# Six products of values and gates in the experts' first quarter on ScalarE, in parts of 64 columns

## The chip, the cores and the metric

The kernel runs on the 8 cores of one Trainium2 chip, each core on its own share of the tokens. The metric is the time of one execution on the device in microseconds, that of the slowest core. Each core has five engines with a line of instructions of their own: TensorE (PE in the profile, its weight loads PEld), VectorE (DVE), ScalarE (ACT), GpSimd (POOL) and SyncE (SP), which issues the DMA transfers here. They wait for each other through semaphores only; within one engine the written order is the order of execution.

## The reference

One block of a Perceiver: cross attention, linear attention, and a layer with an attention of experts and a feed-forward part. The change lies in the attention of experts (16 heads, 8 experts of which 2 are chosen for each token, 64 values a head):

```python
s = sigmoid(einsum('bsd,hed->bhse', x, Wsel))        # gates, top 2 of 8 kept, the rest zero
gv = s * mask
v = einsum('bsd,bhse,hedp->bhsp', x, gv, Wv)         # values: sum over experts of gate times projection
att = softmax(einsum('bhsp,bhtp->bhst', q, k) / 8)
o = einsum('bhst,bhtp->bhsp', att, v)
out = einsum('bhsp,bhse,hepd->bsd', o, go, Wo)       # go: gates of the output, made in the same way
```

## The kernel before

`perceive` (the two first attentions, up to about 488 us of the trace) is followed by `mixture_attention` (about 490 to 652 us) and `feed_forward`. `mixture_attention` works on two tiles of 128 tokens (OWN = 2) and takes the 16 heads in four quarters q of four heads (QHEADS = 4). A step is one tile in one quarter, u = 2q + t; within it the heads h = 0 to 3 are taken in turn, and n = 4u + h counts all. The first quarter is n = 0 to 7. A fixed order written out by hand in `step` of each engine sets what comes after what.

For each head TensorE projects the tokens to the values of all 8 experts (`project_v`, six matmuls into one of two PSUM banks `vbank`, 512 columns, ordered as 64 values by 8 experts). VectorE multiplies them by the gates (`gate_v`, L1759, into `gated_v`, two buffers) and sums over the experts (L1763, into `v`). TensorE weighs `v` with the turned attention (`sum_v`, L1904, into `obank`). ScalarE copies the result (`copy_o`, L1613), GpSimd spreads it over the experts times the output's gates (`gate_o`, L1545), TensorE turns it (`turn_o`, L1912, into `gbank`), ScalarE rounds it (`round_o`, L1617, `mo_o_hi`), VectorE takes the rest (`split_o`, L1767, `mo_o_lo`), and TensorE multiplies by the output's weights (`project_out`, L1924, 12 matmuls). These stages of successive heads are interleaved: in the step of n, TensorE does `project_v(n)`, `sum_v(n-1)`, `turn_o(n-2)`, `project_out(n-3)`.

Beside this VectorE has, in the first quarter alone, the gates of the other three quarters to work out (`later_gates`, on 384 columns: L1694 reciprocals, L1700 maxima, L1702 `mo_equal`, L1707 `mo_ranked`, L1711, L1715, L1719, L1721), and in each step the softmax: `softmax_front` for the next tile (L1742 row maximum, L1744) and `softmax_back` (L1749 to L1753, `att`), which TensorE turns in the middle of `project_out` of h = 0 (`turn_att`, L1885). In every second step it makes the rotary products for the next queries and keys (`rope_products`, L1735). ScalarE has the exponentials of the softmax (L1604), and rounds the weights for the next quarter (L1429, L1433, L1449), whose rest GpSimd or VectorE takes (L1437, L1442, L1453).

ScalarE's order in the step of n is: exponentials (h = 0) or the copy of the turned attention (h = 1); a rounding of weights, for `wv` after a wait for `v_projected` of n; `copy_o(n-1)`; `round_o(n-2)`. VectorE's is: rotary products; `softmax_back` (h = 0); `gate_v(n)`; `split_o(n-2)`; a part of `later_gates`; further splits; `softmax_front` (h = 3).

Of the kernel before, what the change touches and what calls it, by code (L numbers as in the profile page):

```python
# [10 lines left out]
ALU = mybir.AluOpType  # L11
ACT = mybir.ActivationFunctionType
AX_X = mybir.AxisListType.X

P = 128
# [1326 lines left out]
EXPERTS, MOE_DIM = 8, 64  # L1342
# [11 lines left out]
def mixture_attention(nc, io, g):  # L1354
# [5 lines left out]
    with ExitStack() as ctx:  # L1360
        def sb(name, shape, dt=F32):
            return ctx.enter_context(nc.sbuf_tensor(name, shape, dt))

        def bank(name):
            return ctx.enter_context(nc.psum_tensor(name, [P, 512], F32))

        def sem(name):
            return g.sem(name)
# [17 lines left out]
        gate = sb("mo_gate", [P, QUARTERS, OWN, 2, QHEADS, EXPERTS])  # L1386
# [6 lines left out]
        gated_v = sb("mo_gated_v", [P, 2, EP])  # L1393
# [18 lines left out]
        v_projected, v_gated, v_ready = sem("mo_v_projected"), sem("mo_v_gated"), sem("mo_v_ready")  # L1412
# [18 lines left out]
        def round_wo(act, q, h):  # L1431
            act.wait_ge(wo_loaded[h], 16 * (q + 1))
            nc.scalar.activation(wo_hi[:, h], wo_raw[:, h], ACT.Copy).then_inc(wo_rounded, 1)  # L1433
# [13 lines left out]
        def round_wqk(act, q):  # L1447
            act.wait_ge(wqk_loaded, 16 * (q + 1))
            nc.scalar.activation(wqk_hi[:, :, :, :], wqk_raw[:, :], ACT.Copy).then_inc(wqk_rounded, 1)  # L1449
# [39 lines left out]
        vbank = [bank(f"mo_vbank{i}") for i in range(2)]  # L1489
# [97 lines left out]
        @block.scalar  # L1587
        def _(act):
            def copy_x(w):
                act.wait_ge(xn_transposed, w + 1)  # L1590
                nc.scalar.activation(xnT[:, w], turned_x[w], ACT.Copy).then_inc(xnT_copied, 1)
                nc.scalar.activation(x_hi[:, :, w], turned_x[w].rearrange("p (c t) -> p c t", c=CH), ACT.Copy).then_inc(x_rounded, 1)

            def first_gate_exps():
                act.wait_ge(gate_logits_ready, 1)
                nc.scalar.activation(gate_exp[:, 0].rearrange("p t c -> p (t c)"), first_logits, ACT.Exp, scale=-1.0).then_inc(gate_exps_ready, 1)

            def later_gate_exps(t):
                act.wait_ge(gate_logits_ready, t + 2)
                nc.scalar.activation(gate_exp[:, 1:, t], later_logits[t].rearrange("p (q c) -> p q c", q=QUARTERS - 1), ACT.Exp, scale=-1.0).then_inc(gate_exps_ready, 1)  # L1600

            def exps(u):
                act.wait_ge(shifted_ready, u + 1)
                nc.scalar.activation(exped[:, :, :], shifted[:, :, :], ACT.Exp, scale=MOE_DIM ** -0.5).then_inc(exps_ready, 1)  # L1604

            def copy_attT(u):
                act.wait_ge(att_turned, u + 1)
                nc.scalar.activation(attT[:, :, :], turned_att.rearrange("p (h q) -> p h q", h=QHEADS), ACT.Copy).then_inc(attT_copied, 1)

            def copy_o(u, h):  # L1610
                n = QHEADS * u + h
                act.wait_ge(o_ready, n + 1)
                nc.scalar.activation(o[:, h], obank[:, h * MOE_DIM:(h + 1) * MOE_DIM], ACT.Copy).then_inc(o_copied, 1)  # L1613

            def round_o(n, h):
                act.wait_ge(o_turned, n + 1)
                nc.scalar.activation(o_hi[:, h % 2], gbank[:, :], ACT.Copy).then_inc(o_rounded, 1)  # L1617

            def step(q, t, slot, first, last, final):
                u = OWN * q + t  # L1620
                par = slot % 2
                for h in range(QHEADS):
                    n = QHEADS * u + h
                    if h == 0:
                        exps(u)
                    if h == 1:
                        copy_attT(u)
                    if t == 0 and not first:
                        act.wait_ge(out_done, n - 3)
                        round_wo(act, q, h)  # L1630
                    if t == OWN - 2 and h == 1 and not final:
                        act.wait_ge(qk_projected, u + 2)
                        round_wqk(act, q + 1)
                    if t == OWN - 1 and not final:
                        act.wait_ge(v_projected, n + 1)
                        round_wv(act, q + 1, h)
                    if h == 0 and not first:
                        copy_o(u - 1, QHEADS - 1)
                    if h > 0:
                        copy_o(u, h - 1)  # L1640
                    if not (first and h < 2):
                        round_o(n - 2, h)
                    if final and not last and h == QHEADS - 1:
                        round_ff_biases(act)
                        make_marks(act)
                    if last and h >= 2:
                        round_ff(act, h - 2)

            inverse_deviation_scalar(nc, act, g, rstd_sems)
            nc.scalar.activation(g.warm[:, :], g.ones[:, 0:1], ACT.Exp)  # L1650
            for t in range(OWN):
                copy_x(t)
            first_gate_exps()
            round_wo(act, 0, 0)
            for t in range(OWN):
                later_gate_exps(t)
            for h in range(1, QHEADS):
                round_wo(act, 0, h)
            steps(act, step)
            LAST = QHEADS * QUARTERS * OWN  # L1660
            copy_o(QUARTERS * OWN - 1, QHEADS - 1)
            round_o(LAST - 2, 0)
            round_ff(act, 2)
            round_o(LAST - 1, 1)
            round_ff(act, 3)
            nc.scalar.activation(g.warm[:, :], g.ones[:, 0:1], ACT.Sqrt)

        @block.vector
        def _(dve):
# [85 lines left out]
            def gate_v(u, h):  # L1755
                n, q, t = QHEADS * u + h, u // OWN, u % OWN
                dve.wait_ge(gates_ready, 1 if q == 0 else 2)
                dve.wait_ge(v_projected, n + 1)
                nc.vector.tensor_tensor(gated_v[:, h % 2].rearrange("p (d e) -> p d e", e=EXPERTS),  # L1759
                                        vbank[h % 2][:, :].rearrange("p (d e) -> p d e", e=EXPERTS),  # L1760
                                        gate[:, q, t, 0, h].unsqueeze(1).to_broadcast([P, MOE_DIM, EXPERTS]), ALU.mult).then_inc(v_gated, 1)
                dve.wait_ge(v_gated, n + 1)
                nc.vector.tensor_reduce(v[:, h], gated_v[:, h % 2].rearrange("p (d e) -> p d e", e=EXPERTS), AX_X, ALU.add).then_inc(v_ready, 1)  # L1763

# [598 lines left out]
```

## Time and profile before

| | us |
|---|---|
| median of 3 runs | 679.07 (677.52 to 680.52) |
| the profiled execution | 679.13 |
| its span, slowest core (6) | 677.3 |
| spans of the 8 cores | 673.7 to 677.3 |
| TensorE busy | 624.1 (92%) |
| VectorE busy | 465.8 (69%) |
| ScalarE busy | 403.6 (60%) |
| GpSimd busy | 360.8 (53%) |

The span runs from the first to the last instruction of a core; 1.8 us of the execution lie around it. The shares are means over the whole span; a change in one stage is to be judged by the busy times and the waits of that stage. A busy TensorE is one that has matmuls in work, at whatever clock it is granted.

### The profile page before, as it was taken

How to read it: one execution, taken by the hardware profiler on the slowest of the kernel's cores; microseconds unless marked ns; L12 is line 12 of the kernel's file. 1: busy time of each engine (PE TensorE's matmuls, PEld its weight loads, DVE VectorE, ACT ScalarE, POOL GpSimd, SP SyncE). 2: the span in 40 equal slices, each digit the busy share in tenths (PEclk: the TensorE clock that was granted, in tenths of full speed). 3: DMA queues.
4: the chain of work that ended last, by engine and by line, in shares of the span. 5: the costliest groups of instructions: out<-in, count | busy, mean ns of one | idle time of the engine just before them, and what ended most of it. 6: DMA issues, size and time to landing. Idle time of an engine off the chain costs nothing. (4 is left out here: it accounts for less than half of the span.)

```text
span 677.3 us, 23760 instructions; the slowest of 8 cores (673.7 to 677.3 us)
## 1 busy us (share of the span) xinstructions
PE 624.1 (92%) x9729; PEld 559.5 (83%) x9729; DVE 465.8 (69%) x1011; ACT 403.6 (60%) x902; POOL 360.8 (53%) x564
## 2 busy tenths in 40 slices
PE   3989999999999999999999999998688899999886
PEld 2879899898988989899989898887576778888676
DVE  2565675665666656667667665669688998888766
ACT  2667767767667676676776766654542353535241
POOL 5574564563563645646547464336047577776240
PEclk9999999999999999999999999999897999999899
DMA  6152222322223221222222121000077234331000
GB/s 179 46 127 69 69 74 69 98 76 63 80 51 99 74 68 43 51 67 47 64 47 66 42 60 43 14 9 2 1 204 265 63 126 156 126 126 64 1 1 16
DMA packets 42539, 49.85 MB, mean 74 GB/s; under 512 B 24184, under 2 KB 27964, under 8 KB 42432
## 3 DMA queue, kind: packets, MB, share of 16 engines
q1 hardware_dynamic: 42432, 48.33, 25.6%
q8 instruction: 79, 1.29, 0.8%
q14 instruction: 28, 0.23, 0.1%
HBM read 45.94 MB, written 0.33 MB: 68 GB/s over the span
## 5 line engine op out<-in xcount | busy, mean ns | idle before, releaser
L402 POOL TENSOR_TENSOR xa_ctx_lo<-xa_ctx_ring,xa_ctx_hi 128x516 fp32r<-128x516 f32 x64 | 82.5, 1290 | 94.4 <-ACT xa_ctx_hi L539 94.4
L565 ACT ACTIVATE xa_probs<-xa_score,xa_neg_max 128x257 f32<-128x257 f32 x256 | 102.9, 483 | 32.1 <-DVE xa_neg_max L736 32.1
L731 DVE SCALAR_TENSOR_TENSOR xa_kT_lo<-xa_kbank,xa_bk,xa_kT_hi 128x258 fp32r<-128x258 f32 x128 | 61.6, 482 | 49.5 <-ACT xa_kT_hi L552 46.3
L740 DVE COPY xa_probsT<-xa_ptrans 128x512 f32<-128x512 f32 x63 | 43.5, 691 | 72.0 <-PE xa_ptrans L1080 71.5
L1046 PE MATMUL xa_kbank<-xa_ctx_hi,xa_wk_hi 128*128 128x258 f32 x256 | 79.2, 310 | 6.3 <-issue 2.8
L552 ACT ACTIVATE xa_kT_hi<-xa_kbank,xa_bk 128x258 fp32r<-128x258 f32 x128 | 61.4, 483 | 39.0 <-PE xa_kbank L1046 38.3
L736 DVE TENSOR_REDUCE xa_neg_max<-xa_score 128x2 f32<-128x514 f32 x128 | 82.1, 683 | 0.2 <-PE xa_score L1072 0.2
L1080 PE MATMUL xa_ptrans<-ident,xa_probs 128*128 128x128 f32 x508 | 76.2, 272 | 2.4 <-ACT xa_probsT L569 1.7
L1059 PE MATMUL xa_vbank<-xa_wv_hi,xa_ctx_hi 128*128 128x256 f32 x256 | 77.2, 302 | 0.0
L1046 PE MATMUL xa_kbank<-xa_ctx_hi,xa_wk_lo 128*128 128x258 f32 x256 | 72.9, 285 | 0.0
L1046 PE MATMUL xa_kbank<-xa_ctx_lo,xa_wk_hi 128*128 128x258 f32 x256 | 72.8, 284 | 0.0
L1059 PE MATMUL xa_vbank<-xa_wv_hi,xa_ctx_lo 128*128 128x256 f32 x256 | 71.8, 281 | 0.0
L1059 PE MATMUL xa_vbank<-xa_wv_lo,xa_ctx_hi 128*128 128x256 f32 x256 | 71.7, 280 | 0.0
L558 ACT ACTIVATE xa_v<-xa_vbank 128x512 f32<-128x512 f32 x64 | 38.2, 597 | 43.3 <-PE xa_vbank L1059 43.3
L1080 PEld LDWEIGHTS xa_ptrans<-ident,xa_probs 128*128 128x128 f32 x508 | 58.7, 140 | 2.8 <-ACT xa_probsT L569 1.9
L1545 POOL TENSOR_TENSOR mo_gated_o<-mo_o,mo_gate 128x512 f32<-128x512 f32 x32 | 36.7, 1147 | 42.1 <-ACT mo_o L1613 42.0
L1046 PEld LDWEIGHTS xa_kbank<-xa_ctx_hi,xa_wk_hi 128*128 128x128 f32 x256 | 48.7, 190 | 10.2 <-issue 8.3
L427 POOL TENSOR_TENSOR xa_last_part<-xa_v_last_rows,xa_probs 128x68 f32<-128x68 f32 x64 | 20.2, 315 | 58.3 <-issue 48.1
L1093 PEld LDWEIGHTS xa_vbank<-xa_v,xa_probsT 128*32 128x32 f32 x4096 | 41.8, 110 | 10.1 <-issue 6.0
L1046 PEld LDWEIGHTS xa_kbank<-xa_ctx_lo,xa_wk_hi 128*128 128x128 f32 x256 | 49.1, 192 | 0.0
L1046 PEld LDWEIGHTS xa_kbank<-xa_ctx_hi,xa_wk_lo 128*128 128x128 f32 x256 | 48.9, 191 | 0.0
L1093 PE MATMUL xa_vbank<-xa_v,xa_probsT 128*32 128x17 f32 x4096 | 48.1, 186 | 0.5 <-DVE xa_probsT L957 0.3
(373 smaller groups left out, 1815.6 us busy)
## 6 DMA issues: line engine op xcount, KB each, us to landing
xa_ctx_ring<-in_ctxT SPq DMA_DIRECT2D x64, 258.0 KB, 3.0
mo_wv_raw<-in_mo_wv SPq DMA_DIRECT2D x16, 512.0 KB, 4.3
mo_wo_raw<-in_mo_wo SPq DMA_DIRECT2D x16, 512.0 KB, 4.8
xa_o_rows<-xa_o_part SPq DMA_DIRECT2D x248, 8.0 KB, 1.7
xa_v_last_rows<-v_last_dram SPq DMA_DIRECT2D x64, 34.0 KB
mo_wqk_raw<-in_mo_wqk SPq DMA_DIRECT2D x4, 512.0 KB, 5.0
mo_wv_raw<-in_ff_w SPq DMA_DIRECT2D x4, 512.0 KB, 4.0
x<-in_x SPq DMA_DIRECT2D x14, 128.0 KB, 2.9
```

Source lines behind the costliest of these rows:

```text
L402: nc.gpsimd.tensor_tensor(ctx_lo[:, n % CTX_PARTS], ctx_ring[:, n % BPT], ctx_hi[:, n % CTX_PARTS].bitcast(F32), ALU.subtract).then_inc(ct ...
L552: nc.scalar.activation(kT_hi[:, n % 2, c], kbank[c][:, 0:KEY_COLS], ACT.Identity, bias=bk[:, c:c + 1]).then_inc(k_rounded[c], 1)
L558: nc.scalar.activation(v[:, n % 2, :, :, 0:HEAD_DIM], vbank[:, :].rearrange("p (c h d) -> p c h d", c=CH, h=HEADS), ACT.Copy).then_inc(v_c ...
L565: nc.scalar.activation(probs[:, n % 2, gr], score[:, gr, 0:KEYS], ACT.Exp, bias=neg_max[:, gr:gr + 1]).then_inc(probs_ready, 1)
L731: nc.vector.scalar_tensor_tensor(kT_lo[:, n % 2, c], kbank[c][:, 0:KEY_COLS], bk[:, c:c + 1], kT_hi[:, n % 2, c].bitcast(F32), ALU.add, AL ...
L736: nc.vector.tensor_reduce(neg_max[:, 2 * c:2 * c + 2], score[:, 2 * c:2 * c + 2, 0:KEYS], AX_X, ALU.max, negate=True).then_inc(max_ready, 1)
L740: nc.vector.tensor_copy(probsT[:, 1], ptrans[:, :]).then_inc(pT_copied[1], 1)
L1046: ins = nc.tensor.matmul(kbank[c][:, 0:KEY_COLS], w[:, d, feats], part[:, n % CTX_PARTS, d], start=(k == 0), stop=(k == 5))
L1059: ins = nc.tensor.matmul(vbank[:, c * DIM:(c + 1) * DIM], part[:, n % CTX_PARTS, d, keys], w[:, d], start=(k == 0), stop=(k == 5))
L1080: ins = nc.tensor.transpose(area[:, (2 * kc + gr) * P:(2 * kc + gr + 1) * P], probs[:, n % 2, 2 * c + gr, kc * P:(kc + 1) * P], g.ident[:, :])
L1093: ins = nc.tensor.matmul(heads_out[rows, gr], probsT[:, gr // 2, 2 * kc + gr % 2, rows], v[:, n % 2, kc, GROUP_HEADS * gr + j], start=(kc ...
L1545: nc.gpsimd.tensor_tensor(gated_o[:, h % 2].rearrange("p (e d) -> p e d", e=EXPERTS), o[:, h].unsqueeze(1).to_broadcast([P, EXPERTS, MOE_D ...
```

## The change

For n = 2 to 7 the product of values and gates is taken out of VectorE's `gate_v` and done by ScalarE in a new function `gate_first_v`: for each of the 8 experts one ACTIVATE (Copy) of the 64 columns of that expert, read from `vbank` and written to `gated_v` with a stride of eight words, whose scale is the expert's gate, a column of one number for each of the 128 partitions. It is placed at the end of the head's instructions on ScalarE, behind `copy_o(n-1)` and `round_o(n-2)`. It waits for `v_projected` and, for the buffer, for the sum of n-2. VectorE keeps the sum over the experts, which waits for the eighth part. The heads n = 0 and 1 and the later quarters stay as they were.

```diff
--- before.py
+++ after.py
@@ -1607,6 +1607,15 @@
                 act.wait_ge(att_turned, u + 1)
                 nc.scalar.activation(attT[:, :, :], turned_att.rearrange("p (h q) -> p h q", h=QHEADS), ACT.Copy).then_inc(attT_copied, 1)
 
+            def gate_first_v(n, t, h):
+
+                act.wait_ge(v_projected, n + 1)
+                act.wait_ge(v_ready, n - 1)
+                out, values = (z.rearrange("p (d e) -> p d e", e=EXPERTS) for z in (gated_v[:, h % 2], vbank[h % 2][:, :]))
+                for e in range(EXPERTS):
+                    ins = nc.scalar.activation(out[:, :, e], values[:, :, e], ACT.Copy, scale=gate[:, 0, t, 0, h, e:e + 1])
+                ins.then_inc(v_gated, 1)
+
             def copy_o(u, h):
                 n = QHEADS * u + h
                 act.wait_ge(o_ready, n + 1)
@@ -1640,6 +1649,8 @@
                         copy_o(u, h - 1)
                     if not (first and h < 2):
                         round_o(n - 2, h)
+                    if q == 0 and n >= 2:
+                        gate_first_v(n, t, h)
                     if final and not last and h == QHEADS - 1:
                         round_ff_biases(act)
                         make_marks(act)
@@ -1755,10 +1766,11 @@
             def gate_v(u, h):
                 n, q, t = QHEADS * u + h, u // OWN, u % OWN
                 dve.wait_ge(gates_ready, 1 if q == 0 else 2)
-                dve.wait_ge(v_projected, n + 1)
-                nc.vector.tensor_tensor(gated_v[:, h % 2].rearrange("p (d e) -> p d e", e=EXPERTS),
-                                        vbank[h % 2][:, :].rearrange("p (d e) -> p d e", e=EXPERTS),
-                                        gate[:, q, t, 0, h].unsqueeze(1).to_broadcast([P, MOE_DIM, EXPERTS]), ALU.mult).then_inc(v_gated, 1)
+                if q > 0 or n < 2:
+                    dve.wait_ge(v_projected, n + 1)
+                    nc.vector.tensor_tensor(gated_v[:, h % 2].rearrange("p (d e) -> p d e", e=EXPERTS),
+                                            vbank[h % 2][:, :].rearrange("p (d e) -> p d e", e=EXPERTS),
+                                            gate[:, q, t, 0, h].unsqueeze(1).to_broadcast([P, MOE_DIM, EXPERTS]), ALU.mult).then_inc(v_gated, 1)
                 dve.wait_ge(v_gated, n + 1)
                 nc.vector.tensor_reduce(v[:, h], gated_v[:, h % 2].rearrange("p (d e) -> p d e", e=EXPERTS), AX_X, ALU.add).then_inc(v_ready, 1)
```

ScalarE's line at the places of n = 2, n = 3 and the start of n = 4, before (each row is one instruction: line, operation, what is written and what is read, shape):

```order
L1449 ACTIVATE mo_wqk_hi<-mo_wqk_raw 128x1024
L1613 ACTIVATE mo_o<-mo_obank 128x64 x2
L1617 ACTIVATE mo_o_hi<-mo_gbank 128x512
L1613 ACTIVATE mo_o<-mo_obank 128x64
L1617 ACTIVATE mo_o_hi<-mo_gbank 128x512
L1604 ACTIVATE mo_exped<-mo_shifted 128x128
L1429 ACTIVATE mo_wv_hi<-mo_wv_raw 128x1024
L1613 ACTIVATE mo_o<-mo_obank 128x64
L1617 ACTIVATE mo_o_hi<-mo_gbank 128x512
L1608 ACTIVATE mo_attT<-mo_sbank 128x128
```

and in the changed kernel, where `copy_o` stands on L1622, `round_o` on L1626 and the new parts on L1616:

```order
L1449 ACTIVATE mo_wqk_hi<-mo_wqk_raw 128x1024
L1622 ACTIVATE mo_o<-mo_obank 128x64 x2
L1626 ACTIVATE mo_o_hi<-mo_gbank 128x512
L1616 ACTIVATE mo_gated_v<-mo_vbank,mo_gate 128x64 x8
L1622 ACTIVATE mo_o<-mo_obank 128x64
L1626 ACTIVATE mo_o_hi<-mo_gbank 128x512
L1616 ACTIVATE mo_gated_v<-mo_vbank,mo_gate 128x64 x8
L1604 ACTIVATE mo_exped<-mo_shifted 128x128
L1429 ACTIVATE mo_wv_hi<-mo_wv_raw 128x1024
L1622 ACTIVATE mo_o<-mo_obank 128x64
L1626 ACTIVATE mo_o_hi<-mo_gbank 128x512
L1616 ACTIVATE mo_gated_v<-mo_vbank,mo_gate 128x64 x8
```

Behind each rounding of `mo_o_hi` there are now eight parts; ahead of those of n = 4 stand the exponentials of the softmax, a rounding of weights, a copy and a rounding.

VectorE's line from the first reciprocal of `later_gates` over n = 2 and n = 3, before:

```order
L1694 RECIPROCAL mo_sigmoid<-mo_gate_den 128x128
L1759 TENSOR_TENSOR mo_gated_v<-mo_vbank,mo_gate 128x512
L1763 TENSOR_REDUCE mo_v<-mo_gated_v 128x64
L1767 TENSOR_TENSOR mo_o_lo<-mo_gbank,mo_o_hi 128x512
L1694 RECIPROCAL mo_sigmoid<-mo_gate_den 128x128
L1759 TENSOR_TENSOR mo_gated_v<-mo_vbank,mo_gate 128x512
L1763 TENSOR_REDUCE mo_v<-mo_gated_v 128x64
L1767 TENSOR_TENSOR mo_o_lo<-mo_gbank,mo_o_hi 128x512
L1694 RECIPROCAL mo_sigmoid<-mo_gate_den 128x128
```

and in the changed kernel, where the sum stands on L1775, `split_o` on L1779 and the reciprocal on L1705:

```order
L1705 RECIPROCAL mo_sigmoid<-mo_gate_den 128x128
L1775 TENSOR_REDUCE mo_v<-mo_gated_v 128x64
L1779 TENSOR_TENSOR mo_o_lo<-mo_gbank,mo_o_hi 128x512
L1705 RECIPROCAL mo_sigmoid<-mo_gate_den 128x128
L1775 TENSOR_REDUCE mo_v<-mo_gated_v 128x64
L1779 TENSOR_TENSOR mo_o_lo<-mo_gbank,mo_o_hi 128x512
L1705 RECIPROCAL mo_sigmoid<-mo_gate_den 128x128
```

The two products are gone; the sums and all behind them keep their order. Nothing moves on TensorE, GpSimd and SyncE.

## Rows read from the trace of the kernel before

**Rows 1.** Busy us (and instructions) of each engine in three stretches, with clock, core 6
```profile
core 6: us, PE busy (x) PEld busy (x) DVE busy (x) ACT busy (x) POOL busy (x), PEclk, DMA share, GB/s
506.00:527.00 21.00, 17.37 (x177) 13.51 (x175) 17.96 (x31) 5.43 (x13) 16.35 (x12) 0.84 0.72 240
527.00:548.00 21.00, 17.13 (x197) 14.01 (x196) 20.52 (x34) 7.42 (x15) 9.60 (x10) 1.00 0.17 51
548.00:610.00 62.00, 62.00 (x745) 51.90 (x745) 54.21 (x79) 29.50 (x53) 48.70 (x33) 1.00 0.43 145
```

**Rows 2.** TensorE's waits from 509 to 549 us: total us, times, longest
```profile
PE mo_sbank L1885 <- DVE mo_att L1753: 5.0, 3, 2.9
PE mo_gbank L1912 <- POOL mo_gated_o L1545: 1.2, 2, 0.9
PE mo_qkbank L1854 <- DVE mo_cross L1735: 0.8, 1, 0.8
PE mo_obank L1904 <- DVE mo_v L1763: 0.5, 1, 0.5
```

**Rows 3.** Timeline of VectorE: start, duration in us, what, idle time before it
```profile
514.17 0.69 DVE L1759 TENSOR_TENSOR mo_gated_v<-mo_vbank,mo_gate 128x512 f32<-128x512 f32 x1 [1.25 <-PE mo_vbank L1894]
...
514.90 0.69 DVE L1763 TENSOR_REDUCE mo_v<-mo_gated_v 128x64 f32<-128x512 f32 x1
...
516.15 0.69 DVE L1767 TENSOR_TENSOR mo_o_lo<-mo_gbank,mo_o_hi 128x512 fp32r<-128x512 f32 x1 [0.56 <-ACT mo_o_hi L1617]
...
518.28 0.69 DVE L1763 TENSOR_REDUCE mo_v<-mo_gated_v 128x64 f32<-128x512 f32 x1
...
521.04 1.46 DVE L1702 TENSOR_TENSOR mo_equal<-mo_sigmoid,mo_top 128x384 f32<-128x384 f32 x1
...
522.43 0.28 DVE L1742 TENSOR_REDUCE mo_row_max<-mo_sbank 128x4 f32<-128x128 f32 x1
...
524.87 0.69 DVE L1763 TENSOR_REDUCE mo_v<-mo_gated_v 128x64 f32<-128x512 f32 x1
...
526.08 2.26 DVE L1707 TENSOR_TENSOR mo_ranked<-mo_equal,mo_rank 128x384 f32<-128x384 f32 x1
...
528.96 0.56 DVE L1711 TENSOR_TENSOR mo_first_best<-mo_ranked,mo_top 128x384 f32<-128x384 f32 x1
...
541.48 0.69 DVE L1763 TENSOR_REDUCE mo_v<-mo_gated_v 128x64 f32<-128x512 f32 x1
```

**Rows 4.** Timeline of ScalarE, the same columns
```profile
515.52 0.60 ACT L1617 ACTIVATE mo_o_hi<-mo_gbank 128x512 fp32r<-128x512 f32 x1 [0.79 <-PE mo_gbank L1912]
...
523.07 0.31 ACT L1604 ACTIVATE mo_exped<-mo_shifted 128x128 f32<-128x128 f32 x1 [4.59 <-DVE mo_shifted L1744]
...
524.23 0.20 ACT L1613 ACTIVATE mo_o<-mo_obank 128x64 f32<-128x64 f32 x1
...
524.34 0.59 ACT L1617 ACTIVATE mo_o_hi<-mo_gbank 128x512 fp32r<-128x512 f32 x1
...
539.86 0.60 ACT L1617 ACTIVATE mo_o_hi<-mo_gbank 128x512 fp32r<-128x512 f32 x1 [1.18 <-PE mo_gbank L1912]
```

**Rows 5.** ScalarE, groups by shape (busy us, mean ns), and one row of its timeline
```profile
L518 ACT ACTIVATE xa_oT<-xa_kbank,xa_bv 128x128 f32<-128x128 f32 x30 | 9.6, 380 | 1.5 <-PE xa_kbank L1017 1.4
...
L1613 ACT ACTIVATE mo_o<-mo_obank 128x64 f32<-128x64 f32 x32 | 6.9, 215 | 16.0 <-PE mo_obank L1904 15.9
...
L1608 ACT ACTIVATE mo_attT<-mo_sbank 128x128 f32<-128x128 f32 x8 | 2.2, 278 | 8.6 <-PE mo_sbank L1885 8.6
...
300.47 0.64 ACT L518 ACTIVATE xa_oT<-xa_kbank,xa_bv 128x128 f32<-128x128 f32 x2
```

**Rows 6.** Timeline of TensorE
```profile
517.18 0.66 PE L1912 MATMUL mo_gbank<-ident,mo_gated_o 128*128 128x128 f32 x4
...
547.07 0.33 PE L1885 MATMUL mo_sbank<-ident,mo_att 128*128 128x128 f32 x1 [1.68 <-DVE mo_att L1753]
```

**Rows 7.** Timeline of GpSimd
```profile
521.04 1.05 POOL L1545 TENSOR_TENSOR mo_gated_o<-mo_o,mo_gate 128x512 f32<-128x512 f32 x1
...
525.52 2.40 POOL L1437 TENSOR_TENSOR mo_wv_lo<-mo_wv_raw,mo_wv_hi 128x1024 fp32r<-128x1024 f32 x1
```

## The prediction

> **What bounds the kernel now.** I read the busy times by stretch first. From 506 to 548 us, which holds the first quarter of the experts, TensorE is busy 17.4 and 17.1 of 21 us, while VectorE is busy 20.5 of the second 21; from 548 to 610 TensorE has no idle time in 62 us [rows 1]. So time lost in the first quarter is not won back behind it: TensorE has no slack in which to catch up. Next the waits of TensorE in that quarter: 7.5 us in all, 6.3 of it for VectorE and 1.2 for GpSimd [rows 2]. One of these waits (2.9 us, for the first attention tile) ends at 509.1, before any head that the change touches. That leaves 5.0 - 2.9 + 0.8 + 0.5 = 3.4 us in which TensorE waits for VectorE, the longest the 1.68 us ahead of the turn of `att` at 547.07 [rows 2, 6]. So VectorE, not ScalarE, sets the pace here, and ScalarE idles through most of it (5.4 and 7.4 of 21 us) [rows 1].
>
> **The change part by part.** Heads are counted n = 4u + h; the change moves n = 2 to 7.
>
> What VectorE loses: six products. The one of n=2 starts at 514.17 and the sum behind it at 514.90 [rows 3], so each takes 0.71 to 0.73 us out of VectorE's line; 6 x 0.71 = 4.3 us if nothing else came of it.
>
> What ScalarE gains: 48 ACTIVATEs of 128x64, each with a scale read from a column of `gate`. None like it is in the trace. Its parts are: a plain 128x64 copy from PSUM takes 215 ns; a 128x128 one with a column operand (the bias of L518) takes 380 where one without (L1608) takes 278, so the column adds about 0.10 [rows 5]. That makes 0.315 us for one. Back to back they overlap: two of L518 take 0.64 together, so the second starts 0.26 after the first, 0.12 less than its duration [rows 5]. The pitch is then 0.315 - 0.11 = 0.205, say 0.2, and a block of eight lasts 7 x 0.205 + 0.315 = 1.75 us; with the hand-over to VectorE the sum starts 1.8 us after the block. Bounds: without any cost for the column the pitch is 0.11, as from the copy at 524.23 to the rounding at 524.34 [rows 4]; with no overlap at all it is 0.30 to 0.32. The stride of eight words in input and output is in no row; I take it as free, since the product on VectorE reads the same pattern at 0.68 us for 512 columns, and keep the upper bound for it. The Trainium skill ("ScalarE: Activation LUTs", What ACT_TABLE_LOAD costs) gives 186 ns + 0.833 ns a column, 93 ns more for each pointer operand and an overlap of 93 ns: 0.24 a piece. By that the working below would give +5.0 us instead of +3.5; the rows are for this kernel's own forms and I stay with them.
>
> Where it stands: in ScalarE's line the block comes behind `copy_o` of the head before and `round_o` of n-2, and the latter waits for TensorE to turn o. On VectorE the sum of n now waits for that block, and behind it in line stand `split_o`(n-2), the gate steps, the attention softmax and the rotary products; TensorE waits for each of them. The working:
>
> n=2. `round_o` starts at 515.52 and frees ScalarE 0.48 later (its 0.59 less an overlap of 0.11) [rows 4]. Block 516.0, sum 517.8 instead of 514.90: 2.9 late. `split_o`(0), which before stood idle for its rounding till 516.15, starts at 518.4: 2.3 late [rows 3]. The turn of head 1's o needs that split, ends 0.68 and a hand-over later: 519.1 instead of 517.18, 2.0 late [rows 6].
>
> n=3. That turn feeds the next rounding (0.66 later, 519.85), block 520.3, sum 522.1 instead of 518.28: 3.8 late [rows 3].
>
> Softmax of tile 1. Before, `mo_equal` at 521.04 took 1.46 us where the like operation at 528.96 takes 0.56; it ended with GpSimd's product, which began at 521.04 and took 1.05 [rows 3, 7]. Now it comes at 524.9, after GpSimd's product is done, and wins back 0.9. The row maximum at 522.43 goes to 525.4, 2.9 late, and so does the turn of `att`.
>
> n=4. The exponentials at 523.07 go to 526.0; the block comes 1.16 (to the copy), 0.11 and 0.48 later, at 527.8, the sum at 529.6 instead of 524.87: 4.7 late [rows 3, 4]. `mo_ranked` at 526.08 took 2.26 us and ended with GpSimd's weight split (525.52, 2.40 us) [rows 3, 7]; both now move, the split by 2.9 and `mo_ranked` by 4.7, so it starts as the split ends and takes 0.6. That wins back 1.7: VectorE is 3.0 late at the rotary products, and TensorE with it.
>
> n=5 and n=6. The block is done 0.4 to 0.8 us after VectorE comes free; the 0.71 us of the product that it need not do pays for that. Both stay 2.8 to 3.0 late.
>
> n=7. The rounding at 539.86 waits for a turn that is 2.8 late: 542.7, block 543.2, sum 545.0 instead of 541.48: 3.5 late [rows 3, 4]. Everything behind it on VectorE, the softmax of tile 2 among it, is 3.5 late, so the turn of `att` at 547.07 goes to 550.6 [rows 6]. TensorE is full from there on [rows 1].
>
> Sum: +3.5 us. The profiled execution took 679.1 us (span 677.3), the median of the runs is 679.07, so either base gives the same: **682.6 us**, 0.5% more. Nothing is removed from DMA queues, GpSimd or TensorE, and no instruction of theirs is added.
>
> By the bounds of the pitch: at 0.11 each block lasts 0.98 us, the sums of n=2 and 3 are both 2.2 late, the two collisions with GpSimd give 0.9 and 0.6 back, n=5 and 6 regain most, n=7 is 0.8 late: +0.8, 679.9. At 0.30 each block is 0.8 longer than in the working, and it lies on the path in n=2, 3, 7 and now in 4 or 6 also, some four times: +7, 686.1.
>
> **The rivals.**
>
> Faster: VectorE's relief reaches TensorE. VectorE's busy 20.5 of 21 us and TensorE's 3.4 us of waits for it speak for it [rows 1, 2]; the gain is at most these 3.4: 675.7. It decides if ScalarE's block ends before VectorE gets to the sum. Against it: at n=2 VectorE waited for the projection itself (product at 514.17) and the block can't start before 516.0 [rows 3, 4], and the later roundings follow turns that wait in their turn for VectorE. Even a block of no length would bring no more than about 1.2 in my working. The Trainium skill ("Perfetto Trace Analysis", Optimizing Scalar/DVE Operations) says that with a saturated DVE moving work to ScalarE may make sense; the condition is met here, and this rival is what would follow. Chance 0.07.
>
> Nothing to be seen: the lateness is taken up somewhere behind 548, in idle time that I don't see as such, or the heads catch up in the first quarter: about 680. TensorE's full 62 us speak against it [rows 1]. Chance 0.06.
>
> A cheap block (pitch near 0.11, the column operand costing nothing): 679.9. The 0.10 us between L518 and L1608 speak against it. Chance 0.12.
>
> A dear block (pitch 0.27 or more, through the stride or less overlap): 685 to 686.1. Chance 0.13.
>
> A slower clock on top: the granted clock in 506 to 527 is 0.84, half speed (1.2 of 2.4 GHz) for a part of it, after TensorE had idled 2.9 us [rows 1, 2]. 0.16 x 21 = 3.4 us of full-speed work were lost there. In the changed kernel TensorE idles some 3.5 us more between 516 and 551, the longest wait 2.5 us. One more low stretch, half as costly, would add 1.7: 684.3. Chance 0.17.
>
> **How the numbers follow.** The forecast as worked, with pitches of 0.18 to 0.25 (681.3 to 684.3), has 0.45. What a measurement here can tell from no change is about 0.5%, 3.4 us. Over that: 0.28 of the forecast's 0.45, 0.16 of the clock's 0.17, all 0.13 of the dear block: slower 0.57. Within it: 0.17 of the forecast, 0.01, the cheap block's 0.12 and the 0.06 of nothing seen: same 0.36. Faster 0.07. The range 680.0 to 686.0 leaves out the faster case, half the cheap block and of nothing seen, and the tail of the dear one: 0.07 + 0.09 + 0.03.
>
> **What would show it.** Right: 48 rows of 128x64 on ScalarE in six blocks at a pitch of about 0.2 us; VectorE's sum of n=2 some 2.9 us later against the projection than before, with the idle time ahead of the sums put down to ScalarE (4.9, 2.2 and 2.4 us for n=2 to 4, against 1.25 for the projection before); TensorE waiting 1.6 us for `mo_v` at n=2, 2.1 for the first turned `att` of tile 1 and 2.5 for that of tile 2; `mo_equal` and `mo_ranked` with 384 columns at 0.6 us; no change in width of the stretch behind the first quarter. Wrong: a pitch off 0.2 scales the loss by three to four blocks; if `mo_ranked` still collides with GpSimd, 1.7 us more are lost; if the sums don't wait, the faster rival holds; if the clock is granted lower between 516 and 555, the last one.

## The result, and the profile after

The changed kernel takes 688.24 us (median of 4 runs, 686.70 to 688.76). Over the comparable runs its time is 1.0115 times that of the kernel before, with a 95% interval of 1.0091 to 1.0138: **+7.8 us, 1.15% slower**. The forecast was 682.6 in 680.0 to 686.0: slower, but by less than half of what came. (The two medians by themselves lie 9.2 us apart and the profiled executions 9.6; the text goes by the ratio, and the profile's 9.6 is taken apart below.)

The same four kinds of rows as before, now of the changed kernel. Busy time by stretch (us, then busy time and instructions of TensorE, its weight loads, VectorE, ScalarE, GpSimd, then granted clock, DMA share, GB/s), to hold against [rows 1]:

```profile
506.00:527.00 21.00, 15.94 (x202) 12.10 (x190) 13.89 (x21) 6.80 (x24) 15.28 (x10) 0.84 0.71 249
527.00:548.00 21.00, 16.60 (x187) 14.01 (x188) 15.18 (x27) 13.89 (x46) 9.54 (x9) 1.00 0.14 51
548.00:561.00 13.00, 10.54 (x80) 8.44 (x79) 11.15 (x17) 6.59 (x12) 7.44 (x5) 0.87 0.23 82
561.00:610.00 49.00, 48.09 (x570) 40.43 (x570) 43.25 (x66) 21.87 (x41) 36.80 (x24) 1.00 0.46 149
```

VectorE, busy 20.5 of 21 us from 527 to 548 before, is busy 15.2 now: its relief is real, and it became idle time. From 548 on, where TensorE had no idle time before, it now idles 2.5 of 13 us, and its clock there is 0.87. ScalarE's new work, the instructions that made or read `mo_gated_v` (duration min/median/max in ns):

```profile
L1616 ACT ACTIVATE mo_gated_v<-mo_vbank,mo_gate x48: 375/414/450, 517.1 to 546.6; 128x64 f32<-128x64 f32 x48
```

ScalarE's own order of time shows one rounding and the block behind it (start, us, x instructions, idle time before it and what ended it):

```profile
520.12 0.22 ACT L1622 ACTIVATE mo_o<-mo_obank 128x64 f32<-128x64 f32 x1 [1.22 <-PE mo_obank L1916]
521.10 0.60 ACT L1626 ACTIVATE mo_o_hi<-mo_gbank 128x512 fp32r<-128x512 f32 x1 [0.76 <-PE mo_gbank L1924]
521.59 1.80 ACT L1616 ACTIVATE mo_gated_v<-mo_vbank,mo_gate 128x64 f32<-128x64 f32 x8
```

Eight take 1.80 us, so with 0.41 for one the pitch is (1.80 - 0.41) / 7 = 0.20, as worked out. What VectorE does with it, in its order of time, to hold against [rows 3]:

```profile
519.00 0.69 DVE L1775 TENSOR_REDUCE mo_v<-mo_gated_v 128x64 f32<-128x512 f32 x1 [4.10 <-ACT mo_gated_v L1616]
519.60 0.68 DVE L1779 TENSOR_TENSOR mo_o_lo<-mo_gbank,mo_o_hi 128x512 fp32r<-128x512 f32 x1
...
523.50 0.69 DVE L1775 TENSOR_REDUCE mo_v<-mo_gated_v 128x64 f32<-128x512 f32 x1 [2.36 <-ACT mo_gated_v L1616]
...
526.26 0.56 DVE L1713 TENSOR_TENSOR mo_equal<-mo_sigmoid,mo_top 128x384 f32<-128x384 f32 x1
526.74 0.28 DVE L1753 TENSOR_REDUCE mo_row_max<-mo_sbank 128x4 f32<-128x128 f32 x1
...
531.05 0.69 DVE L1775 TENSOR_REDUCE mo_v<-mo_gated_v 128x64 f32<-128x512 f32 x1 [2.50 <-ACT mo_gated_v L1616]
...
532.25 0.55 DVE L1718 TENSOR_TENSOR mo_ranked<-mo_equal,mo_rank 128x384 f32<-128x384 f32 x1
...
533.42 1.42 DVE L1722 TENSOR_TENSOR mo_first_best<-mo_ranked,mo_top 128x384 f32<-128x384 f32 x1
...
547.17 0.69 DVE L1775 TENSOR_REDUCE mo_v<-mo_gated_v 128x64 f32<-128x512 f32 x1 [1.44 <-ACT mo_gated_v L1616]
```

The idle times at n=2 to 4 stand where the forecast had them, with 4.9, 2.2 and 2.4 us. Two more, not shown there with a number, are 1.20 us at n=6, where the block was to be done 0.4 to 0.8 us after VectorE comes free, and 1.44 us at n=7. Not foreseen at all was `mo_first_best`, 0.56 us before and 1.42 now. TensorE's waits from 511 to 555 (us in total, times, longest), to hold against [rows 2]:

```profile
PE mo_sbank L1897 <- DVE mo_att L1764: 4.4, 2, 2.5
PE mo_obank L1916 <- DVE mo_v L1775: 2.1, 3, 1.0
PE mo_qkbank L1866 <- DVE mo_cross L1746: 1.7, 1, 1.7
PE mo_gbank L1924 <- DVE mo_o_lo L1779: 0.4, 1, 0.4
PE mo_gbank L1924 <- POOL mo_gated_o L1545: 0.4, 1, 0.4
```

9.0 us, against 4.6 in the same stretch of the kernel before (the 7.5 less the 2.9 of tile 0). The clock, by TensorE's busy time and granted clock around the last of these waits:

```profile
546.00:550.00 4.00, 4.00 (x35) 1.00 0.01 4
550.00:553.00 3.00, 0.54 (x5) 0.88 0.00 0
553.00:557.00 4.00, 4.00 (x24) 0.66 0.18 36
```

TensorE waits 2.46 us for the attention of tile 2, and in the next 4 us its granted clock is 0.66 of 2.4 GHz: it was at the lower of its two levels, 1.2 GHz, for much of that time.

**All eight cores.** One core misleads here, so from each core's trace I took the start of the first turn of `att` in each tile (the MATMUL of L1897 into `mo_sbank`; 552.76 is that of tile 2 on the profiled core). The first two stretches between turns hold the six moved heads, the third holds the work just behind them, then come four that are the same in both kernels (18.2, 15.5, 18.2 and 19.0 us), then the rest. Us, mean of eight cores and spread, with core 6, the profiled one, apart:

```
                        before: mean (spread)    after: mean (spread)   mean   core 6
turn of tile 0 at       508.0 (506.4 to 509.8)   508.6 (506.3 to 510.6)  +0.6   +1.4
tile 0 to 1              14.8 (14.7 to 15.2)      18.0 (17.2 to 19.1)    +3.2   +2.9
tile 1 to 2              22.2 (22.0 to 22.8)      24.2 (23.4 to 25.4)    +2.0   +1.4
tile 2 to 3              15.6 (all)               17.0 (15.6 to 18.0)    +1.4   +2.4
from tile 7 to the end   43.9 (43.5 to 44.9)      44.3 (42.5 to 45.4)    +0.4   +1.5
span                    675.5                    683.2                   +7.6   +9.6
```

So the first two stretches cost 5.2 us (4.3 on core 6), where the forecast had 3.5 for the queue on ScalarE and what follows from it. What lies behind them costs 1.8 on the mean and 3.9 on core 6, the core that ends last; the forecast's sum had nothing there.

### The profile page after: what moved, and what is told of

Same layout as the page of the kernel before. It is cut to its first block and busy times, and to the rows that moved or that the text cites. A ratio compares the mean times of both kernels' runs of the same rounds, so it can differ in the third digit from the quotient of the medians.

```text
span 687.0 us, 23808 instructions; the slowest of 8 cores (681.4 to 687.0 us)
## 1 busy us (share of the span) xinstructions
PE 628.5 (91%) x9729; PEld 562.4 (82%) x9729; DVE 461.9 (67%) x1005; ACT 413.0 (60%) x950; POOL 358.6 (52%) x564
## 5 line engine op out<-in xcount | busy, mean ns | idle before, releaser
L1093 PEld LDWEIGHTS xa_vbank<-xa_v,xa_probsT 128*32 128x32 f32 x4096 | 41.7, 110 | 10.9 <-issue 6.8
L427 POOL TENSOR_TENSOR xa_last_part<-xa_v_last_rows,xa_probs 128x68 f32<-128x68 f32 x64 | 20.1, 314 | 57.6 <-issue 47.4
```

The lines of the kernel that those rows point to most:

```text
L1093: ins = nc.tensor.matmul(heads_out[rows, gr], probsT[:, gr // 2, 2 * kc + gr % 2, rows], v[:, n % 2, kc, GROUP_HEADS * gr + j], start=(kc ...
```

## The experiments

The chips differed: on some of them two to all eight of the cores ran the experts, whichever kernel it was, at a granted clock of 0.81 (the middle stretches then take 17.6 and 20.8 instead of 15.6 and 18.2, a span of some 12 us more), so I compare ratios on the same chip, and stretches of cores at full clock. Cores 2 and 4 of e1, from 550 to 600 us, show the two kinds (columns as above):

```profile
550.00:600.00 50.00, 50.00 (x540) 41.85 (x539) 39.61 (x56) 21.74 (x39) 33.67 (x24) 0.81 0.43 138
```

```profile
550.00:600.00 50.00, 50.00 (x589) 42.30 (x590) 44.34 (x66) 23.43 (x43) 41.13 (x26) 1.00 0.42 147
```

The kernel before was profiled only on the first chip; every stretch of it that is named below is from there.

**e1: the block ahead of the copy and the rounding.** All six heads stay on ScalarE. A line left out of the diff below makes the block of n=2 wait for the sum of n=1 too; in the change it waits for that of n=0.

```diff
+                    if q == 0 and n >= 2:
+                        gate_first_v(n, t, h)
                     if h == 0 and not first:
                         copy_o(u - 1, QHEADS - 1)
...
                         round_o(n - 2, h)
-                    if q == 0 and n >= 2:
-                        gate_first_v(n, t, h)
```

> The eight parts stand ahead of the copy and the rounding of o on ScalarE (right behind a rounding of weights), so that they start when the values are projected. Theory of the queue (the block is late because it stands behind the rounding of o): the first two stretches between turns of att, 14.7 to 15.2 and 22.0 to 22.8 us before, 17.2 to 19.1 and 24.2 in the changed kernel, come back to within 0.5 us of before; in all at most 0.5 us over before if the clock keeps out of it, since the working gives +0.0. Theory of the clock alone (the loss is one of low granted clock that the blocks on ScalarE bring about however they are placed): at least 4 us over before remain. Rival, the cost of the parts themselves (48 times two engines at one PSUM bank pair): the first two stretches stay 3 us or more over before.

Measured: 693.22 against 692.71, ratio 1.0011 (0.9994 to 1.0028). ScalarE, then VectorE, at n=2 on core 4:

```profile
514.74 1.82 ACT L1616 ACTIVATE mo_gated_v<-mo_vbank,mo_gate 128x64 f32<-128x64 f32 x8 [2.62 <-PE mo_vbank L1906]
```

```profile
516.66 0.69 DVE L1775 TENSOR_REDUCE mo_v<-mo_gated_v 128x64 f32<-128x512 f32 x1 [2.22 <-ACT mo_gated_v L1616]
```

The block now starts with its projection and costs VectorE 2.22 us of idle time there instead of 4.10. The first stretch is 15.1 to 15.7 us on all cores; the second is 22.6 to 24.2 on those at full clock, and the third there is 15.6. The same 48 instructions, as long as in the change (1.8 a block), cost 0.1% in this place, which can't be told from nothing. By the mean of the first two stretches they cost 1.5 us instead of 5.2, more than the 0.5 expected: most of what the change costs is its place in ScalarE's line.

**e4: a fixed scale.** The place is that of the change; only the column operand is gone, so the gates are left out for these six heads.

```diff
-... ACT.Copy, scale=gate[:, 0, t, 0, h, e:e + 1])
+... ACT.Copy, scale=1.0 + e)
```

> The changed kernel, but each of the eight parts is scaled by a fixed number in place of the gate's column, so the gates are left out for these six heads. By the rows a part then costs 0.11 us in place of 0.20 and a block 0.98 in place of 1.75 to 1.8. The working then gives +1.1 us by the queue instead of +3.7: the first two stretches fall by 2.6 us together. If the length of the block doesn't matter, only where it stands, they stay. The clock may add up to 4 us to either.

Measured: 693.52 against 692.71, 1.0010 (0.9995 to 1.0024). One block:

```profile
517.20 1.17 ACT L1616 ACTIVATE mo_gated_v<-mo_vbank 128x64 f32<-128x64 f32 x8
```

The column costs (1.80 - 1.17) / 8 = 0.08 us a part, so my 0.10 was about right. With blocks 0.6 us shorter the first two stretches are 16.2 to 17.2 and 22.7, against 17.2 to 19.1 and 23.4 to 25.4 of the change. On the mean of the cores that is 39.4 us together, 2.9 less than in the change and 2.4 more than before. In time nothing is left that can be told from no change (the interval ends at 1.7 us), where e2, with the full blocks, cost 1.0080 on the same chip. So the length of the block counts beside its place.

**e3 and e6: which heads.** Only heads 4, 5 and 6 on ScalarE, or only heads 2 and 3, at the change's place.

```diff
-                    if q == 0 and n >= 2:
+                    if 4 <= n <= 6:     # e6: 2 <= n <= 3
                         gate_first_v(n, t, h)
```

> Only heads n = 4, 5, 6 are gated on ScalarE; 2, 3 and 7 are back on VectorE. By the working these three heads cost between -0.1 and +0.2 us in all, since VectorE is busy with gate steps and rotary products while their blocks run: time within 1 us of before. If every block costs the same (the rival that each of six takes its share of 7.8 us), it is 3.9 us over before. If the clock is lowered by any idle time added, the third stretch is 18.0 instead of 15.6.

> Only heads 2 and 3 on ScalarE, at the place of the change. By the working they make 3.0 of the 3.6 us of the queue's loss, and with head 2's sum seen 3.7 us late where 2.9 was worked out, some 4 of 5.3: the first stretch between turns of att is 18 to 19 us as in the changed kernel, the second is back within 1 us of before, and the whole is 3 to 5 us over before (0.45 to 0.75%). If each block costs the same, it is a third of the changed kernel's loss: 1.8 to 2.6 us.

Measured: e3 692.23 against 692.71, 0.9998 (0.9983 to 1.0013), first stretch 14.3 to 15.0, second 22.6 to 23.3. e6 684.83 against 681.29, **1.0071** (1.0045 to 1.0097), +4.8 us, first stretch 17.1 to 19.9, second 22.8 to 23.1. Two heads make over half of the loss (the change costs 1.0107 on e6's chip, below): around n=2 VectorE had idle time anyway (1.25 and 0.56 us) [rows 3], so that the relief gave little there. Three heads in the busy middle neither cost nor bring anything that shows in the time. In neither is the third stretch longer.

**e7: the split ahead of the sum.** If VectorE stands still for the block while `split_o` could run, the other order should win back what hangs on the split.

```diff
+                    if not (q == 0 and n >= 2):
+                        gate_v(u, h)
                     if not (first and h < 2):
                         split_o(n - 2, h)
+                    if q == 0 and n >= 2:
+                        gate_v(u, h)
```

> The changed kernel with VectorE's rest of the rounding of o ahead of the sum over the experts, for heads 2 to 7. If the loss comes from what is queued behind VectorE's wait for the block, above all this rest, for which TensorE waits at the next turn of o, the first stretch is 1.0 us shorter and the whole 1.5 to 2.5 us below the changed kernel. If the loss is only that the sum itself is late, nothing changes or it is up to 1 us more, as the sum comes 0.6 us later.

Measured: 683.17 against 681.29, 1.0058 (1.0031 to 1.0086). VectorE on core 5:

```profile
517.68 0.69 DVE L1779 TENSOR_TENSOR mo_o_lo<-mo_gbank,mo_o_hi 128x512 fp32r<-128x512 f32 x1 [1.90 <-ACT mo_o_hi L1626]
519.45 0.69 DVE L1775 TENSOR_REDUCE mo_v<-mo_gated_v 128x64 f32<-128x512 f32 x1 [1.07 <-ACT mo_gated_v L1616]
```

The split fills part of the idle time. On the same chip the change itself (e8) cost 1.0107, and the first two stretches are 38.6 to 39.9 us here against 40.7 to 43.8 there: about half of the loss hung on work that stood behind the waiting sum. Some 3.3 us came back, more than the 1.5 to 2.5 expected.

**e8: the change again**, the control of e5 to e7.

> The changed kernel itself once more, as the measure for the runs beside it. Theory of queue and clock together: the first two stretches between turns of att are 4.4 to 5.7 us over before on every core (queue), whatever the clock of the rest, and the whole is 5.5 to 8 us over before (0.8 to 1.15%). If the clock adds nothing where TensorE is already granted less than full speed, the ratio is nearer to 0.8%, as the queue alone would give. With the warm turns of the earlier run at +0.8%, warm turns win something only if this one is above +1.0%.

Measured: 687.20 against 681.29, 1.0107 (1.0079 to 1.0136). The third stretch is 18.0 instead of 15.6 on three of eight cores. One of them, TensorE around the turn of tile 2:

```profile
546.00:549.00 3.00, 1.03 (x9) 1.00 0.02 5
549.00:553.00 4.00, 3.53 (x18) 0.57 0.05 8
553.00:556.00 3.00, 3.00 (x29) 1.00 0.83 333
```

**e2 and e9: the waits kept, the clock held.** The changed kernel, with 10 and 14 matmuls of 128x128 from the identity into an idle bank of PSUM ahead of the turns of `att` of tiles 1 and 2, so that TensorE works where it would wait.

```diff
+                        if turn_step in WARM_AT:   # {1: 10, 2: 14}
...
+                            keep_warm(nc, g, outbank[1 - par], WARM_AT[turn_step])
```

> The changed kernel with 10 and 14 matmuls of 128x128 into an idle bank ahead of the turn of att of tiles u = 1 and 2, where TensorE waits for VectorE for 2.0 and 2.5 us. If the third stretch between turns (15.6 us before, 18.0 changed, on five of eight cores) is longer because the clock was granted at half after these waits, it comes back to 15.6 on nearly all cores, and the time falls by 2 to 4 us against the changed kernel, to 684 to 686. If the clock has nothing to do with it, the time is that of the changed kernel or up to 1 us more, since the turns only fill waits. The first two stretches stay as in the changed kernel in either case.

> The changed kernel with 10 and 14 matmuls into an idle bank ahead of the turns of att of tiles 1 and 2, as before, now beside the changed kernel on the same chip. If the part of the loss beyond the queue comes from low granted clock that TensorE's waits bring about, and the chip grants full clock elsewhere, then the third stretch between turns is 15.6 us on all cores (it is 18.0 on five and on three of eight in the two profiles of the changed kernel) and the time is 1 to 2.5 us under the changed kernel. If the low clock has another cause, the two have the same time within 0.7 us and the third stretch is 18.0 on some cores.

**e10: the change beside e9**, its control.

> The changed kernel, for comparison on the same chip: 1.0 to 1.2% over before if the chip grants full clock to most cores.

Measured: e2 698.31 against 692.71, 1.0080 (1.0057 to 1.0103); e9 695.91 and e10 697.72 against 691.28, 1.0106 (1.0039 to 1.0173) and 1.0124 (1.0049 to 1.0199). The times alone settle nothing: 1.8 us between e9 and e10, inside their intervals, and e2 had no control on its chip. The stretches do. TensorE around the turn of tile 2 in e9, core 2, which is at full clock there:

```profile
544.00:549.00 5.00, 5.00 (x45) 1.00 0.00 0
549.00:553.00 4.00, 4.00 (x32) 1.00 0.72 217
553.00:557.00 4.00, 4.00 (x40) 1.00 0.58 169
```

The third stretch is longer than usual on 12 of the 24 cores of the changed kernel's three profiles (5, 3 and 4 of 8), and on 0 of the 16 with these matmuls (e2, e9). (For a core at 0.81 longer means 18.9 us, on three cores of e10, instead of 17.6.) On six others of the 24 it is the second stretch that is longer, 25.3 or 25.4 us instead of at most 24.2, and there the clock fell behind the turn of tile 1 (on core 1 of the change TensorE waited 1.98 us for it, and its granted clock in the next 4 us is 0.66); that too is seen on none of the 16. So the fallen clock behind these two turns is a result of TensorE's wait there, and it accounts for the 2.4 us of the third stretch. It is not a matter of the wait's length alone: in e7, where it is 1.85 to 1.87 us on all eight cores, the third stretch is 18.0 on core 1 and 15.6 on the others.

The first two stretches stay about as long as in the change (17.6 to 20.1 and 23.4 to 24.2 in e9). That does not yet clear the clock of them, for it also falls at places that these matmuls leave as they are; the cores of like clock, compared below, do.

**e5: heads 4 to 7, placed between copy and rounding, and VectorE's gate steps ahead of the sum.** The waits are taken from both sides: ScalarE does the block before it has to wait for the turn, and VectorE has other work in the meantime.

```diff
                         copy_o(u, h - 1)
+                    if 4 <= n < 8:
+                        gate_first_v(n, t, h)
                     if not (first and h < 2):
                         round_o(n - 2, h)
...
+                    if 4 <= n < 8:
+                        later_gates(n)
                     gate_v(u, h)
```

> Heads 4 to 7 alone on ScalarE; their block stands between the copy of o and the rounding of o, and on VectorE the gate steps for the later quarters stand ahead of the sum over the experts, so that VectorE has work while ScalarE multiplies. If the loss of the change is one of order only, the relief of VectorE now reaches TensorE: by the working the turn of att of tile 2 comes 2.4 us earlier than before, and since order of ScalarE cost about 1 us more than worked out in the earlier run, I expect 1 to 2.5 us under before (0.15 to 0.35%). If parts on ScalarE never pay here, because a block of 1.8 us is longer than the 0.7 us of VectorE's product wherever it stands, the time is that of before or up to 2 us over.

Measured: **676.74 against 681.29, ratio 0.9952 (0.9936 to 0.9968)**, 3.3 us faster than the kernel before, and so faster than both. The sums of n=4, 5 and 7 on core 6:

```profile
526.21 0.69 DVE L1775 TENSOR_REDUCE mo_v<-mo_gated_v 128x64 f32<-128x512 f32 x1 [0.22 <-ACT mo_gated_v L1616]
...
531.40 0.69 DVE L1775 TENSOR_REDUCE mo_v<-mo_gated_v 128x64 f32<-128x512 f32 x1 [0.27 <-ACT mo_gated_v L1616]
...
540.25 0.69 DVE L1775 TENSOR_REDUCE mo_v<-mo_gated_v 128x64 f32<-128x512 f32 x1
```

VectorE waits 0.5 us for ScalarE in all, and the second stretch is 19.8 or 19.9 us on seven of eight cores, against 22.0 to 22.8; the first two together take 34.6 us on the mean, 2.5 less than before. Blocks last 1.8 us here too. The gain is larger than the 1 to 2.5 us expected.

**e11 and e12: the two halves of e5 alone.** e11 is the kernel before with the gate steps ahead of the product for heads 4 to 7 (second part of the diff of e5); e12 has the first part alone.

> The kernel before with one thing of the faster version: for heads 4 to 7 VectorE does the gate steps for the later quarters ahead of the product and the sum. Nothing is on ScalarE. If the gain of the faster version is VectorE's relief, the order alone gives -0.5 to +0.5 us by the working. If the order is what made it faster, it is 2 us or more under before.

> Heads 4 to 7 on ScalarE between the copy and the rounding of o, with VectorE's order as before. By the working it is 1.2 us under before, half of the faster version's gain; the wait of VectorE for the block then remains in heads 4 and 7. If relief of VectorE pays only with the order changed as well, it is that of before or over it.

Measured against 691.28: e11 690.30, 0.9998 (0.9900 to 1.0096); e12 691.25, 1.0042 (0.9953 to 1.0131). Both intervals are too wide for a verdict by time. By stretches, neither half reaches e5: the second one is 21.1 to 23.4 in e11 and 21.8 to 22.7 in e12. The first two together are 36.3 us on the mean in e11, 0.7 less than before, and 37.1 in e12, no less than before, where 1.2 less in time was expected. So the gain of e5, 2.5 us by these stretches, is more than its halves add up to. In e12 VectorE still waits 2.01 us for the block at n=4:

```profile
526.01 0.69 DVE L1775 TENSOR_REDUCE mo_v<-mo_gated_v 128x64 f32<-128x512 f32 x1 [2.01 <-ACT mo_gated_v L1616]
```

## Why the prediction missed, point by point

**What bounds the kernel.** Right: VectorE sets the pace of the first quarter and TensorE has nothing in hand behind it, for what the first two stretches lost came out in the span: on the mean of the cores 0.6 + 5.2 + 1.4 + 0.4 = 7.6 us.

**The price of a block.** Right: 1.80 us worked and measured, pitch 0.20. The pieces were off against each other: one lasts 0.41, not 0.315, and overlaps the next by 0.21, not 0.11. The Trainium skill ("ScalarE: Activation LUTs", What ACT_TABLE_LOAD costs) had 0.24 a piece; the measurement decides for 0.20. That its +5.0 us would have lain nearer to what the queue came to (4.3 to 4.7, below) is chance, since the block was not what was mis-sized.

**The queue, by core 6** (lateness against the turn of tile 0, which itself came 1.36 later: 510.45 against 509.09). Worked, then measured: sum of n=2 2.9, 2.7 (519.00 - 514.90 - 1.36); sum of n=3 3.8, 3.9; row maximum of tile 1 2.9, 2.95; sum of n=4 4.7, 4.8; `mo_equal` and `mo_ranked` at 0.6 us: 0.56 and 0.55. Up to 532 us each step held within 0.2. There the working fails: `mo_first_best` follows 1.2 us behind `mo_ranked`, began 0.04 us behind GpSimd's product (533.38, 1.04 us) and took 1.42 us instead of 0.56; so it did on six of the eight cores. I had moved the two operations that collided before, and not asked what the next one would run into. So the rotary products are 4.0 late, not 3.0 (TensorE's wait for them ended at 530.86 before, and ends at 536.18), the sum of n=7 4.3 instead of 3.5, and the turn of `att` at 552.76 is 552.76 - 547.07 - 1.36 = 4.3 late instead of 3.5. GpSimd's product, and TensorE behind the rotary products:

```profile
533.38 1.04 POOL L1545 TENSOR_TENSOR mo_gated_o<-mo_o,mo_gate 128x512 f32<-128x512 f32 x1 [1.15 <-ACT mo_o L1622]
```

```profile
536.18 0.36 PE L1866 MATMUL mo_qkbank<-mo_x_hi,mo_wqk_hi 128*128 128x256 f32 x1 [1.66 <-DVE mo_cross L1746]
```

**The queue, by the other cores.** On the mean the first two stretches grew by 5.2 us, not 4.3, but not all of that is the queue. TensorE's clock behind the turn of tile 0, ahead of every moved head, differed from core to core and between the two profiles. Core 5 in the 8 us behind that turn, before and after:

```profile
508.90:516.90 8.00, 7.60 (x80) 5.50 (x84) 7.25 (x12) 2.63 (x7) 5.51 (x4) 0.79 0.66 216
```

```profile
506.60:514.60 8.00, 7.81 (x39) 5.50 (x39) 3.76 (x6) 3.22 (x11) 5.48 (x4) 0.60 0.68 200
```

So cores of like clock have to be compared. Where it was 0.79 or 0.80, the first two stretches took 36.8 us before (six cores) and 41.4 to 41.7 after (cores 2, 4 and 7), 4.7 more on the mean. Where it was 0.57 to 0.62, they took 37.7 and 38.0 before (cores 4 and 6) and 42.3 to 42.6 after (0, 3, 5 and 6), 4.6 more; core 1 took 43.7, with its clock fallen once more behind the turn of tile 1. On cores 3, 5, 6 and 7 of the changed kernel the clock fell nowhere else before the turn of tile 2, and they too took 42.4, 42.6, 42.3 and 41.7 us, so these 4.6 to 4.7 us are not made by the clock. The term of 3.5 is therefore 4.3 on the core that I worked on, the 0.8 being `mo_first_best`, and 4.6 to 4.7 by cores of like clock. The rest of the 5.2 is clock: five cores had the lower one after and two before.

**The step that failed most: "TensorE is full from there on", "no change in width".** Wrong. The sum put the clock at nothing and left its fall to a rival. This was read from the kernel before, in which no wait of 2.5 us stands ahead of that stretch. The change puts one there (2.46 us; worked out as 2.5), and behind it the clock fell on 12 of the 24 cores: 2.1 to 2.4 us where it does, 1.3 on a core at 0.81, 2.4 on core 6. The other 1.5 us of core 6 lie behind the turn of tile 7, and there the clock was lower as well. Its first 8 us behind that turn, before and after:

```profile
633.70:641.70 8.00, 8.00 (x54) 6.37 (x55) 4.56 (x7) 1.32 (x4) 1.26 (x2) 0.79 0.01 2
```

```profile
641.80:649.80 8.00, 7.98 (x40) 6.55 (x40) 3.91 (x6) 1.10 (x3) 1.04 (x1) 0.62 0.01 2
```

(0.79 - 0.62) x 8 = 1.4 us of full-speed work. So on core 6, the one that ended last, the lower clock made 3.9 us that the sum did not have, and the queue 0.8.

**The rivals.** The faster one and the cheap block fell with the sums' waits of 4.10, 2.36 and 2.50 us, nothing seen with the time, the dear block with its 1.80. The Trainium skill's advice behind the faster one ("Perfetto Trace Analysis", Optimizing Scalar/DVE Operations) met its condition here and the time went the other way; with four heads and another place (e5) it came true, for 3.3 us. The slower clock came in addition to the forecast, in the place it named (turn of tile 2) and at 2.4 instead of 1.7 us; at 0.17 it was held too unlikely, though each of the eight cores gave it a chance and only the last to end counts. With the terms at their measured size core 6 adds up: 1.4 (already late at tile 0) + 4.3 + 2.4 + 1.5 = 9.6 us, by which its span grew.

**What stays open.** Why core 6 started 1.4 us later, ahead of the change (cores vary there by 3.4 us before and 4.3 after). Whether the change has a part in the clock behind tile 7: it was at 0.62 there on cores 1 and 7 before also, whose tails are 44.9 us, and on cores 2, 4 and 6 after. And why the clock falls behind a wait on one core and not behind the same wait on another.

## What to carry to other kernels

Moving work from a full engine to an idle one is priced by the delay of its consumer, which is the place in the new engine's queue plus the length there: the same 48 instructions cost 1.15% behind a rounding that waits for TensorE and nothing that shows in the time ahead of it, and 32 of them bring 0.5% where the heads are chosen, the block placed and VectorE's other work put ahead of the sum, so that the consumer hardly waits. Look for what the relieved engine can do before it needs the result, and leave out the pieces whose product filled idle time anyway. Compare cores of like clock before putting a difference down to the schedule, follow each moved operation to whatever it now meets on the shared port, and count a longer wait of TensorE, such as the 2.46 us here, twice: once as a wait and once as a clock that may fall behind it.

## What the runs showed of the hardware

- An operation of VectorE of 384 columns with two inputs in SBUF that meets one of GpSimd already begun ends 0.41 to 0.42 us after GpSimd's, however long that one lasts: 521.04 + 1.46 against 521.04 + 1.05 and 526.08 + 2.26 against 525.52 + 2.40 [rows 3, 7], 533.42 + 1.42 against 533.38 + 1.04 after. I had taken it to end with it. One of 128 columns (`mo_att` at 551.95 after, 0.76 us long, 0.29 when alone) ends 0.15 us after GpSimd's, one of 1024 (`mo_wo_lo` at 551.26 before, 3.22 us) 1.08. Where VectorE began first it was not held up: `mo_first_best` took its 0.56 us at 528.96 before, with GpSimd's product beginning at 529.08, and that product took 1.34 us instead of 1.04. The Trainium skill ("SBUF — State Buffer", Who interferes with whom) says that a VectorE instruction with two SBUF inputs contends with a GpSimd one that reads SBUF, and calls the shared port pair an exclusive lock, held for the whole instruction. By that rule the loser runs only once the other is done, and these agree.
- A 128x64 ACTIVATE from PSUM is shown as 414 ns long with a scale by column and 370 with a fixed one, while eight in a row take 1.80 and 1.17 us. For small operations the length of the row of eight is the price, and the duration of a single one is not.
- On two of the chips two to eight of the cores ran the experts at a granted clock of 0.81, whichever kernel it was. It came in pairs of neighbours: in e1 cores 2, 3, 6 and 7 were at 0.81 and 0, 1, 4 and 5 at 1.00, in e3 cores 0 and 1 alone, so cores of one die differ. It costs a core about 12 us, more than anything that the kernels differ by.
- Behind the same wait of TensorE the granted clock falls on some cores and not on others: 2.46 or 2.47 us ahead of the turn of tile 2 on seven cores of the change, with the clock fallen behind it on five; 1.85 to 1.87 us on the eight cores of e7, fallen on one; 1.67 or 1.68 us on six cores before, fallen on none.
